# Graph 0 of a four-layer graph network: later weight loads, b1 added by TensorE, new instruction orders

**Trace summary.** The page is one execution under the profiler, slowest core; times in us unless marked ns, Lnnn a source line. Parts: engine busy times, 40 slices in busy tenths (PEclk is TensorE's granted clock), DMA queues, the critical chain, the costliest instruction groups (busy, mean ns, idle before and its releaser), DMA issues.

```text
span 1195.8 us, 17382 instructions
## 1 busy us (share of the span) xinstructions
PE 1145.8 (96%) x5750; PEld 835.7 (70%) x5750; DVE 884.1 (74%) x2020; ACT 687.2 (57%) x1263; POOL 521.2 (44%) x522
## 2 busy tenths in 40 slices
PE   5788999999999999999999999999999999998997
PEld 4676677777777776786777777777767767676554
DVE  5978678598777887688785987778876868855545
ACT  5537564566647575475655766375754856544443
POOL 1633564345541475325652355424653146523332
PEclk9999999999999999999999999999999999999999
DMA  9235200171003500045000620026000430000000
GB/s 316 72 106 180 67 1 2 39 238 41 2 1 114 190 15 1 1 154 164 1 1 25 215 78 1 1 92 209 18 1 1 150 97 1 1 1 19 1 1 18
DMA packets 40056, 78.76 MB, mean 66 GB/s; under 512 B 4768, under 2 KB 23200, under 8 KB 39968
## 3 DMA queue, kind: packets, MB, share of 16 engines
q1 hardware_dynamic: 38864, 76.60, 19.7%
q10 hardware_dynamic: 1104, 1.05, 0.3%
HBM read 73.44 MB, written 4.19 MB: 65 GB/s over the span
## 4 chain that ended last, share of the span: by engine, by line
PE 85%; DVE 8%; ACT 3%; issue 2%; DMA 1%; POOL 0%; SPq 0%; DVEq 0%; ACTq 0%
PE bank L811 21%; PE bank L663 19%; PE bank L665 18%; PE bank L664 18%; PE bank L669 7%; DVE stats L1088 1%; PE bank L679 1%; DMA adj_rows<-in_adj_dram 1%; DVE gru_work L1225 1%; DMA adj_rows<-in_adjT_dram 1%; DVE edges L1130 1%; DVE gn_lo L1237 1%; DVE gru_work L1218 1%; ACT gru_work L1030 0%; DVE h L1232 0%
## 5 line engine op out<-in xcount | busy, mean ns | idle before, releaser
L1327 POOL TENSOR_TENSOR gru_work<-gru_work,h 128x512 f32<-128x512 f32 x80 | 104.6, 1308 | 371.3 <-ACT gru_work L1030 371.3
L811 PE MATMUL bank<-edges,gn_hi 128*128 128x512 fp8e4 x640 | 244.0, 381 | 3.9 <-DVE gn_lo L1237 3.8
L811 PE MATMUL bank<-edges,gn_lo 128*128 128x512 fp8e4 x640 | 242.8, 379 | 0.0
L663 PE MATMUL bank<-adjT_hi,fn_hi 128*128 128x512 f32 x384 | 157.4, 410 | 4.0 <-DVE adjT_lo L1136 1.6
L665 PE MATMUL bank<-adjT_lo,fn_hi 128*128 128x512 f32 x384 | 150.4, 392 | 0.0
L664 PE MATMUL bank<-adjT_hi,fn_lo 128*128 128x512 f32 x384 | 150.0, 391 | 0.0
L1300 POOL TENSOR_TENSOR rstd<-vareps,neghalf 128x4 f32<-128x4 f32 (+1 forms) x90 | 96.9, 1077 | 110.8 <-DVE vareps L1098 109.6
L811 PEld LDWEIGHTS bank<-edges,gn_hi 128*128 128x128 f16 x640 | 62.5, 98 | 89.0 <-issue 27.7
L1335 POOL TENSOR_TENSOR h_lo<-h,h_hi 128x512 fp32r<-128x512 f32 x80 | 113.7, 1421 | 6.7
L663 PE MATMUL bank<-h_hi,w_hi 128*128 128x512 f32 x240 | 104.2, 434 | 5.3 <-DVE gn_lo L1237 3.4
L811 PEld LDWEIGHTS bank<-edges,gn_lo 128*128 128x128 f16 x640 | 62.9, 98 | 61.5 <-issue 0.3
(11 more groups left out here) (130 smaller groups left out, 2699.5 us busy)
## 6 DMA issues: line engine op xcount, KB each, us to landing
adj_rows<-in_adj_dram SPq DMA_DIRECT2D x64, 512.0 KB, 3.6
adj_cols<-in_adjT_dram SPq DMA_DIRECT2D x58, 512.0 KB, 3.7
xb<-in_x_dram SPq DMA_DIRECT2D x16, 256.0 KB, 5.1
out_dram<-xb SPq DMA_DIRECT2D x16, 256.0 KB, 3.0
hid<-in_adjT_dram SPq DMA_DIRECT2D x2, 512.0 KB, 11.2
gru_work<-in_W_dram ACTq DMA_DIRECT2D x2, 256.0 KB, 6.3
adj_rows<-in_adjT_dram SPq DMA_DIRECT2D x1, 512.0 KB, 8.1
sig_or_convT<-in_adjT_dram SPq DMA_DIRECT2D x1, 512.0 KB, 12.1
```

Of the source, the lines that this page charges most:

```text
L663: pe.matmul(ps, wh, mh, start=start, stop=False)
L811: last = pe.matmul(P_S[c][:, :], piece[:, m, :], edges[:, g % 2, m, half(c)], start=(m == 0 and piece is gn_hi), stop=(m == KT - 1 and pie ...
L1327: pool.tensor_tensor(z_t[:, c, :], z_t[:, c, :], h[:, half(c)], ALU.mult).then_inc(old_part_done, 1)
```

**Old kernel.**

- time, median of 3 runs: 1199.03 us (1198.79 to 1200.47)
- time of the profiled execution: 1197.59 us
- its span: 1195.8 us
- TensorE busy: 1145.8 us (96%)
- VectorE busy: 884.1 us (74%)
- ScalarE busy: 687.2 us (57%)
- GpSimd busy: 521.2 us (44%)

**Task.**

```python
h = relu(layernorm(x)); x = x + L0(h, adj)
h = relu(layernorm(x)); x = x + L1(h, adj)
h = relu(layernorm(x)); x = x + L2(h, adj)
h = relu(layernorm(x)); x = x + L3(h, adj, nodemask)
# L0: agg = eps*h + adj @ h
#     t = agg @ W1 + b1;  t = silu(t * rsqrt(mean(t*t) + 1e-6) * rms_weight);  out = t @ W2 + b2
# L1: g = layernorm(h)*gamma + beta;  out = h + relu((adj @ g) @ W_rel + b_rel + g @ W_root)
# L2: out = adj @ (h @ weight) + bias
# L3: five GRU steps, m = h @ weight[l]; agg = A.T @ m with A = (adj != 0); h = gru(agg, h); then * nodemask
```

**Change tried.** The loads of W1, W2, b1 and rms_weight move from ScalarE's queue to the sync queue, behind the eight columns of graph 0. For graph 0 alone, TensorE adds b1: two more products for each tile, of a 128x128 matrix of 1/128 (`share`) with b1 on every partition, split in hi and lo (`b1_rows` on ScalarE and `b1_rest` on VectorE make them); `mlp1_bias` on VectorE is not run for graph 0, the squares and the norm read the PSUM bank, and a fourth bank holds the tiles. The gather of layer 0 of graph 0 runs half 0 ahead of half 1, and the first W1 products come before the last quarter of half 1. All lists are in a new order, those of the middle graphs and the tail too. Below, of the lists, are the first lines of four heads; of the code, all but the tables of stages.

```diff
 SP_HEAD = [
-    "0 weights, 0 rows 0, 0 mask, 1 x 0, 1 x 1, 1 cols 0, 1 cols 1, 0 rows 1, 0 rows 2, 0 rows 3",
-    "0 rows 4, 0 rows 5, 0 rows 6, 0 rows 7, 1 rows 0, 1 rows 1, 1 rows 2, 1 rows 3, 1 rows 4",
...
+    "0 mlpw, 0 weights, 0 mask, 0 rows 0, 1 x 0, 1 x 1, 1 cols 0, 1 cols 1, 0 rows 1, 0 rows 2",
+    "0 rows 3, 0 rows 4, 0 rows 5, 0 rows 6, 0 rows 7, 1 rows 0, 1 rows 1, 1 rows 2, 1 rows 3",
...
 PE_HEAD = [
-    "0 eps 0, 0 warm 2, 0 gather 0 0 0, 0 warm 2, 0 gather 0 0 1, 0 eps 1, 0 gather 0 1 0",
-    "0 gather 0 1 1, 0 gather 0 0 2, 0 gather 0 1 2, 0 gather 0 0 3, 0 gather 0 1 3, 0 warm 2",
-    "0 mlp1 0, 0 mlp1 1, 0 mlp1 2, 0 mlp1 3, 0 mlp1 4, 0 mlp1 5, 0 mlp1 6, 0 mlp1 7, 0 fold 0",
-    "0 fold 1, 0 fold 2, 0 warm 6, 0 hidT 0, 0 warm 4, 0 fold 3, 0 hidT 1, 0 fold 4, 0 hidT 2",
...
+    "0 warm 18, 0 eps 0, 0 gather 0 0 0, 0 warm 1, 0 gather 0 0 1, 0 eps 1, 0 gather 0 1 0",
+    "0 gather 0 0 2, 0 gather 0 1 1, 0 gather 0 0 3, 0 gather 0 1 2, 0 mlp1 0, 0 mlp1 1, 0 mlp1 2",
+    "0 mlp1 3, 0 gather 0 1 3, 0 mlp1 4, 0 mlp1 5, 0 mlp1 6, 0 mlp1 7, 0 hidT 0, 0 warm 1",
+    "0 hidT 1, 0 hidT 2, 0 warm 1, 0 hidT 3, 0 mlp2 0, 0 fold 0, 0 hidT 4, 0 mlpT 0, 0 fold 1",
...
 ACT_HEAD = [
-    "0 norm 0 0, 0 input 0 0, 0 adj 0, 0 weights 0, 0 norm 0 1, 0 adj 1, 0 input 0 1, 0 norm 0 2",
-    "0 input 0 2, 0 adj 2, 0 norm 0 3, 0 input 0 3, 0 adj 3, 0 adj 4, 0 adj 5, 0 adj 6, 0 adj 7",
-    "0 weights 1, 0 gather 0 0, 0 gather 0 1, 0 square 0, 0 square 1, 0 square 2, 0 square 3",
-    "0 square 4, 0 square 5, 0 square 6, 0 sigmoid 0, 0 sigmoid 1, 0 weights 2, 0 weights 3",
...
+    "0 adj 0, 0 norm 0 0, 0 adj 1, 0 input 0 0, 0 norm 0 1, 0 adj 2, 0 input 0 1, 0 norm 0 2",
+    "0 adj 3, 0 input 0 2, 0 adj 4, 0 norm 0 3, 0 adj 5, 0 input 0 3, 0 adj 6, 0 adj 7",
+    "0 weights 0, 0 b1, 0 gather 0 0, 0 weights 1, 0 square 0, 0 square 1, 0 square 2, 0 square 3",
+    "0 sigmoid 0, 0 gather 0 1, 0 sigmoid 1, 0 sigmoid 2, 0 square 4, 0 sigmoid 3, 0 square 5",
...
 DVE_HEAD = [
-    "0 stats 0 0, 0 eps, 0 var 0 0, 0 stats 0 1, 0 var 0 1, 0 stats 0 2, 0 var 0 2, 0 stats 0 3",
-    "0 var 0 3, 0 input 0 0, 0 adj 0, 0 adj 1, 0 input 0 1, 0 weights 0, 0 adj 2, 0 input 0 2",
-    "0 input 0 3, 0 adj 3, 0 adj 4, 0 adj 5, 0 adj 6, 0 adj 7, 0 weights 1, 0 edge 0, 0 biases",
-    "0 gather 0 0, 1 stats 0 0, 0 gather 0 1, 0 mlp1 0, 0 mlp1 1, 0 mlp1 2, 0 mlp1 3, 0 mlp1 4",
-    "0 msq 0, 0 mlp1 5, 0 edge 1, 0 mlp1 6, 0 mlp1 7, 0 rms 0, 0 rms 1, 0 msq 1, 1 var 0 0",
-    "1 stats 0 1, 0 rms 2, 0 rms 3, 0 msq 2, 0 edge 2, 1 var 0 1, 0 weights 2, 0 hidT 0",
...
+    "0 eps, 0 stats 0 0, 0 var 0 0, 0 stats 0 1, 0 var 0 1, 0 stats 0 2, 0 var 0 2, 0 stats 0 3",
+    "0 var 0 3, 0 adj 0, 0 adj 1, 0 input 0 0, 0 adj 2, 0 input 0 1, 0 adj 3, 0 input 0 2",
+    "0 adj 4, 0 adj 5, 0 input 0 3, 0 adj 6, 0 adj 7, 0 weights 0, 0 b1, 0 gather 0 0",
+    "0 weights 1, 0 biases, 0 edge 0, 0 msq 0, 1 stats 0 0, 1 var 0 0, 0 rms 0, 0 rms 1, 0 msq 1",
+    "1 stats 0 1, 0 gather 0 1, 0 rms 2, 0 rms 3, 0 edge 1, 1 var 0 1, 0 msq 2, 0 hidT 0",
+    "0 hidT 1, 0 rms 4, 0 rms 5, 0 msq 3, 0 edge 2, 0 rms 6, 0 rms 7, 0 hidT 2, 0 hidT 3",
...
@@ -508,7 +506,9 @@
         ag_hi_done = sem("ag_hi_done", 6)
         ag_lo_done = sem("ag_lo_done", 6)
         hid_done = sem("hid_done", KT)
-        hid_biased = sem("hid_biased", KT)
+        b1_hi_done = sem("b1_hi_done", 0)
+        b1_ready = sem("b1_ready", 0)
+        hid_biased = sem("hid_biased", KT, 0)
         squared = sem("squared", KT)
         mseps_done = sem("mseps_done", KT // 2)
         rrms_done = sem("rrms_done", KT // 2)
@@ -559,8 +559,12 @@
             return (0, 0, None, 1, 0)[j] * parts(f, 1) + c + 1
 
 
+
+        b1_hi, b1_lo, share = h_hi[:, 0:H], h_lo[:, 0:H], h_hi[:, H:H + P]
+
+
         def mlp1_bank(f, t):
-            return bank[t % 3] if f == 0 else P_F[(2, 0, 2, 0, 2, 0, 0, 2)[t]]
+            return bank[(0, 1, 2, 5)[t % 4]] if f == 0 else P_F[(2, 0, 2, 0, 2, 0, 0, 2)[t]]
 
         def hidT_bank(f, t):
             return P_F[1 + t % 2] if f == 0 else P_F[1]
@@ -629,6 +633,14 @@
                 sp.wait_ge(out_done, nth(out_done, g, c + 1))
                 sp.dma_start(out[g, half(c), :].rearrange("(t p) d -> p t d", p=P),
                              xb[:, g % 3, tiles(c), :]).then_inc(out_stored, 16)
+
+            def load_mlp_weights(f):
+
+                sp.dma_start(raw[:, O_W1:O_W1 + H], t_in["W1"]).then_inc(mlp_w_in, 16)
+                sp.dma_start(raw[:, O_W2:O_W2 + HB * D].rearrange("p (b d) -> p b d", b=HB),
+                             t_in["W2"].rearrange("(b p) d -> p b d", p=P)).then_inc(mlp_w_in, 16)
+                for dst, name in ((b1_b, "b1"), (rms_b, "rms")):
+                    sp.dma_start(dst[:, :], t_in[name].partition_broadcast(P)).then_inc(mlp_b_in, 16)
 
             def load_weights(f):
 
@@ -708,16 +720,23 @@
                 if t == 0:
                     pe.wait_ge(w_lo_done, 1)
                     pe.wait_ge(h_new, nth(h_new, f - 1, 2))
+                if f == 0:
+                    pe.wait_ge(b1_ready, 2)
+                    if t >= 4:
+                        pe.wait_ge(hid_normed, t - 3)
+                    if t % 4 == 3:
+                        pe.wait_ge(ag_lo_done, 1)
+                    pe.matmul(mlp1_bank(f, t)[:, :], share, b1_hi, start=True, stop=False)
+                    pe.matmul(mlp1_bank(f, t)[:, :], share, b1_lo, start=False, stop=False)
                 pe.wait_ge(ag_lo_done, nth(ag_lo_done, f, 1 if t < TC else 2))
                 if f == 0:
-                    if t >= 3:
-                        pe.wait_ge(hid_biased, t - 2)
+                    pass
                 elif t == 7:
                     pe.wait_ge(mlp_biased, nth(mlp_biased, f, 1))
                 elif t >= 2:
                     pe.wait_ge(hid_biased, nth(hid_biased, f, (1, 2, 3, 4, 6)[t - 2]))
                 ns = slice(t * P, (t + 1) * P)
-                product(mlp1_bank(f, t)[:, :], (ag_hi[:, ns], ag_lo[:, ns]), w(O_W1, H), True, True
+                product(mlp1_bank(f, t)[:, :], (ag_hi[:, ns], ag_lo[:, ns]), w(O_W1, H), f > 0, True
                         ).then_inc(hid_done, 1)
 
             def hid_turn(f, t):
@@ -753,7 +772,7 @@
             def mlp_turn(f, v):
                 pe.wait_ge(mlp_biased, nth(mlp_biased, f, v + 1))
                 if f == 0:
-                    pe.wait_ge(ag_lo_done, 1)
+                    pe.wait_ge(hid_normed, KT)
                 else:
                     pe.wait_ge(hidT_lo_done, nth(hidT_lo_done, f, min(2 * v + 4, KT)))
                 pe.wait_ge(x1_done, nth(x1_done, f, v))
@@ -878,7 +897,7 @@
 
                 if l == 0:
                     pe.wait_ge(other_w_in, N_OTHER)
-                    pe.wait_ge(hid_biased, KT)
+                    pe.wait_ge(hid_normed, KT)
                 elif l >= 3:
                     pe.wait_ge(w_lo_done, l)
                 pe.matmul(bank[l % 3][:, 0:G3], raw[:, R_L + l * D:R_L + (l + 1) * D],
@@ -900,11 +919,6 @@
         @block.scalar
         def _(act):
             act.dma_start(col(EPSC), t_in["epsilon"].partition_broadcast(P)).then_inc(eps_in, 16)
-            act.dma_start(raw[:, O_W1:O_W1 + H], t_in["W1"]).then_inc(mlp_w_in, 16)
-            act.dma_start(raw[:, O_W2:O_W2 + HB * D].rearrange("p (b d) -> p b d", b=HB),
-                          t_in["W2"].rearrange("(b p) d -> p b d", p=P)).then_inc(mlp_w_in, 16)
-            for dst, name in ((b1_b, "b1"), (rms_b, "rms")):
-                act.dma_start(dst[:, :], t_in[name].partition_broadcast(P)).then_inc(mlp_b_in, 16)
 
             act.wait_ge(ident_done, 3)
             act.activation(squares[:, 0:8], neghalf[:, :], ACT.Sigmoid)
@@ -960,9 +974,14 @@
                 act.activation(ag_hi[:, half(c)], P_F[c][:, :], ACT.Copy).then_inc(ag_hi_done, 1)
 
             def square(f, t):
-                act.wait_ge(hid_biased, nth(hid_biased, f, t + 1))
+                if f == 0:
+                    act.wait_ge(hid_done, t + 1)
+                    src = mlp1_bank(f, t)[:, :]
+                else:
+                    act.wait_ge(hid_biased, nth(hid_biased, f, t + 1))
+                    src = hid_tile(f, t)
                 act.wait_ge(squared, nth(squared, f, t))
-                act.activation(squares[:, :], hid_tile(f, t), ACT.Square,
+                act.activation(squares[:, :], src, ACT.Square,
                                accum_out=ssq[:, t:t + 1]).then_inc(squared, 1)
 
             def sigmoid(f, t):
@@ -1045,6 +1064,11 @@
                 act.activation(gn_hi[:, tiles(c), :],
                                P_T[c][:, :].rearrange("p (t d) -> p t d", d=D), ACT.Copy,
                                scale=HSCALE).then_inc(gn_hi_done, 1)
+
+            def b1_rows(f):
+
+                act.wait_ge(mlp_b_in, 32)
+                act.activation(b1_hi, b1_b[:, :], ACT.Copy).then_inc(b1_hi_done, 1)
 
             def weights_hi(f, k):
 
@@ -1143,16 +1167,20 @@
```

(43 more changed lines are left out.)

**Forecast.** It took TensorE to bound the overlapped graphs and VectorE graph 0's layer 0. Savings there of 4, 2, 2 and 1 us made about 9, kept as 8, giving 1191 us, between 1185 and 1196.

**After the run.** Change in run time: +0.47%.

The changed kernel took 1205.08 us (median of five, 1203.32 to 1205.37) against 1199.01 us (1197.29 to 1200.47): 1.0047 times the time before, with a 95% interval of 1.0033 to 1.0062. It is slower, by 6 us, where 1191 us was forecast.

What follows compares the result with a forecast made beforehand.

Steps and rivals of the forecast that it cites:

- the new orders of the middle graphs have almost nothing to win there, and they add no work: Overlapped graphs: TensorE is busy 142.41 of 143 us, so reordering wins almost nothing; no cost entered in the sum.
- strongest counter-argument: Start's rounds and late weights eat the gain; middle orders cost half a microsecond per graph; about 1203 us; slower had chance 0.02.
- b1 leaving VectorE: Graph 0, layer 0: eight b1 adds off VectorE save 5.2 us, less about 1 us for making split b1: 4 us.
- the split gather: Graph 0, layer 0: half 0 ends first, so W1 products start earlier; about 2 of VectorE's 3.35 us idle come back.
- the first column landing sooner: Graph 0's start: with weight loads behind the columns, the first column, 8.05 us to land, comes about 2 us sooner.
- later edges: Edge steps placed later were to give perhaps 1 us more.
- The rounds of squares, rsqrt and norm: Graph 0, layer 0: norm now frees the banks, so tiles 4 to 7 wait for each round; 9 us cut to 8.
- the lead comes off the end: Graph 0's layer 0 cannot overlap another graph, so what this stage loses in length should shorten the whole run.

**Why the prediction was wrong.**

**The main cause.** The new orders of the overlapped graphs cost more than the new start gains. With the old start and only the new orders the kernel took 1214.56 us against 1199.63 us, 15 us more; with the new start and the old orders 1194.42 us, 5 us less. A turn from one graph to the next (from an event in layer 0 of one graph to the same event of the next) takes 143.06 us instead of 140.29 us, and six turns are lengthened.

**The step that failed.** The prediction read "TensorE is busy 142.41 of 143 us" as "the new orders of the middle graphs have almost nothing to win there, and they add no work", and so gave them no term in its sum. The first half is right. The second left out that an engine without idle time has nothing to hide a late input behind: 1.92 us of each turn's 2.77 us are two new waits of TensorE for VectorE. As its strongest counter-argument the prediction named a cost of half a microsecond per graph; it was 2.8 us. That argument's total, about 1203 us, lies near the measured time by luck: it also let the gain at the start be eaten, and the gain was kept.

**How the orders lose.** They add no step, but the same steps of VectorE are busy 2.9 us longer in each turn, because more of them now run while GpSimd works on the GRU state. A lo part of 0.68 us took 1.77 us beside a GpSimd step of 1.60 us, and a column's lo part of 1.22 us took 2.12 us. VectorE, which in one turn has no gap from 521 to 544 us, is then late for the residual add (TensorE waits 0.86 us) and for the next graph's input (1.06 us). When GpSimd's steps on the state at that place were cut to 64 of 512 columns (their results are then incomplete), VectorE's busy time fell by 3.4 us per turn with all of its own steps whole, both waits went, and the kernel took 1195.71 us, 9.4 us less than the changed kernel. When instead three edge steps of VectorE were cut to 128 of 1024 columns, it took 1198.92 us, 6 us less. The Trainium skill's page "SBUF — State Buffer", in its section "SBUF: two separate sides", says that a VectorE operation with two SBUF inputs and a GpSimd operation that reads SBUF take a shared pair of ports as an exclusive lock: the one that starts first has it for its whole instruction, and the other is blocked. The trace agrees as far as the lo part of 1.77 us, which has two SBUF inputs, starts 0.39 us after the GpSimd step beside it and ends 0.56 us after that step's end.

**Not one misplaced step.** With the second half of the next graph's input put back to its old place in VectorE's and ScalarE's lists the kernel took 1205.46 us: TensorE's wait moved to the last column, of the same size. With two edge steps later as well it took 1208.95 us.

**What was right.** The start of graph 0. The prediction summed up about 9 us for it (4 from b1 leaving VectorE, 2 from the split gather, 2 from the first column landing sooner, 1 from later edges) and kept 8; the changed kernel is 9.8 us ahead at graph 0's last gather (93.21 against 103.00 us). The first column landed 2.83 us sooner (about 2 were expected), VectorE's idle time before the first lo part fell from 3.35 to 1.31 us (about 2 were expected), the first lo part started 5.75 us sooner, and the gather of layer 1 started 8.81 us sooner. The rounds of squares, rsqrt and norm, which were feared for tiles 4 to 7, didn't eat the gain. That the lead comes off the end was right in part: with the old orders behind the new start 9.0 us of lead became 5.1 us by graph 7, 3.6 us of it lost by graph 1's layer 1, where the two lists meet. How the 9.8 us divide between the later loads, b1 on TensorE and the split gather was read from the two traces only; no run undid one of them alone.

**What stays open.** Relieving VectorE of GpSimd gave back 9.4 of the 15 us. In three turns where that relief is whole (graphs 3 to 6) a turn takes 141.41 us, against 143.09 us without it and 140.30 us before the change: 0.4 us of the difference is a wait for the last column's lo part, and the rest stands in longer distances between products where the profile shows no new wait. No run shows what causes these. Putting the end of each turn back in the old order on some engines was no test of it: with VectorE, ScalarE and the loads the kernel took 1202.08 us, with TensorE alone 1243.49 us, with all of these 1204.75 us, each time with new waits where the old and new lists meet.

**What to carry to other kernels.**

Where an engine fills 99% of a repeated stage, a new order there has almost nothing to win and, as here, something to lose in every repeat: cost it by the engines that feed the full one, and multiply by the number of repeats. Compare the mean duration of the same step with the same shape before and after; if it grew, look at which steps of other engines run beside it. Lists that were made together are not to be mixed without a cost: measure a start with its own continuation, or expect a loss at the joint (3.6 us at one joint here, and much more where it came back in every turn).

**What was not expected of the hardware.**

- VectorE steps on SBUF of 0.7 to 1.2 us stretched to 1.1 to 2.1 us beside GpSimd, and short ones too: a variance step on 128x4 values, 0.17 us as a rule, took 0.85 us in the first layer after the change, and 0.83 us there before it.
- TensorE's granted clock was 0.94 from 0 to 30 us and 0.91 from 50 to 70 us, where it was 1.00 in both before. The records show two stretches of 3.4 us at 1.2 GHz, from 11.7 and from 56.1 us. The first comes as the gather of layer 0 of graph 0 starts, 0.8 us after TensorE ended an idle time of 3.55 us, and the products there start 0.43 us apart instead of 0.23 us; the second comes at W2 products, after an idle time of 1.73 us behind eight dummy products. Graph 0 now has 32 dummy products instead of 62. Other kernels of this case with the same start show two such stretches, one or, with the edge steps cut short, none, so the start alone doesn't fix them. What they cost is already in the 9.8 us.
